# Two attention layers with routed experts: twenty expert blocks started before the last batch is routed

## The chip, the cores and the metric

The kernel runs on one core of one Trainium2 chip. The metric is the device time of one execution in microseconds (us); the time of a kernel is the median of its runs. Engines are named as in the profile: PE (TensorE, with its weight loads as PEld), DVE (VectorE), ACT (ScalarE), POOL (GpSimd), SP (SyncE, which here only issues DMAs; SPq is its queue).

## What is computed

The input x has 8 batches of 512 tokens of 128 numbers. Four layers follow one another: causal attention with rotary positions (16 heads, 4 key heads), a layer of experts, attention without a mask, and the same layer of experts again. "First seam" and "second seam" below mean the places where an attention layer ends and its layer of experts begins.

```python
x = x + attn_a(layernorm(x))      # causal, rotary
x = x + ffn(layernorm(x))
x = x + attn_b(layernorm(x))      # no mask
x = x + ffn(layernorm(x))

def moe_forward(x, Wg, bg, W1, b1, W2, b2):   # 8 experts, 2 for each token
    gates = softmax(x @ Wg + bg)
    _, top_idx = top_k(gates, 2)
    mask = one_hot(top_idx, E).sum(axis=-2)
    g = gates * mask
    g = g / max(sum(abs(g)), EPS)
    h = gelu(einsum('btd,edh->bteh', x, W1) + b1)
    eo = einsum('bteh,ehd->bted', h, W2) + b2
    return einsum('bte,bted->btd', g, eo)
```

## The kernel before, in words

**Attention.** For each of the 8 batches there are 4 steps of 4 heads. A step has 16 units (4 heads by 4 key tiles), and what each engine does in each unit is written out by hand as strings of short task names (`first_attention`, `second_attention`). In a unit PE makes scores into `st`, ACT turns them into exponentials (`pf` in f32 and `ph` in f16; in the second layer one unit in four has its `ph` made by a DVE cast, L677), POOL makes the rounding rest `pl` (`low_half`, L689), and PE multiplies `ph` and `pl` with the values (`pe_mix`, L367 to L372). `every_step` runs the steps; in the last ones less is prepared for a successor.

**Routing.** Each batch is routed while the next one is in attention, in tasks that begin with r: layer norm rows (`route_rows_normed`, L509), a split into two f16 halves in `send` (`route_high`, `route_low` L1071), a copy of the row for the second expert (`route_rows`, an SP DMA, L1077), a turn and the gate logits on PE (`route_turn` L1011, `route_logits` L1022), the two best experts and the free place in each expert's region on DVE (`route_dve`, tasks rK, rA to rF), places counted on PE (`route_places`), and 8 indirect DMAs on POOL (`route_send`, L1087) that scatter the rows to `slots_in` in DRAM, in one region for each expert. `m.free` holds each region's next free slot.

**The seam.** The function `ends` in each engine's attention part does what the last batch still needs, with nothing of the next layer beside it: POOL sends the last three groups of rows of batch B-2, PE turns y and multiplies it with Wo (`pe_output`, L389), DVE adds it to x, and the whole routing of batch B-1 follows, one engine after the other. Then `dve_blocks_table` builds a table of 39 blocks (expert and first slot of each), `gates_dve` the gates of all tokens, SP pads the end of each region (`pad_regions`, 8 DMAs, L1264), and, when all rows are scattered and padded, SP loads the first block.

**The blocks.** 39 blocks of 256 slots each. SP loads block b (`blocks_sp`, L1278) into one of four buffers of `xb`; PE turns it (`block_turn`, L1310) into PSUM, block by block in turn in the banks `tr` and `pj`; DVE copies it out (`keep_input`, L1408); PE makes the hidden layer (`block_up`, L1324 to L1326); ACT applies Gelu (L1381) and rounds (L1389); DVE makes the rest (`split`, L1417); PE makes the output (`block_down`, L1341, L1343); DVE keeps it (`keep_output`, L1426, L1430, into `ob`, a ring of four); POOL sends it home with two indirect DMAs (`blocks_pool`, L1454). In one loop PE does turn(b+3), up(b+2), down(b), and DVE `take_homes(b+3)`, `keep_input(b+3)`, `split(b+1)`, `keep_output(b)`. Each engine works in the order of its program; across engines only semaphores order the work. At the end the rows are loaded back (L1464) and added to x with their gates (`combine`, L1481).

## Time and profile before

| | |
|---|---|
| median of 3 runs | 1977.67 us (1975.43 to 1978.7) |
| profiled execution: time | 1968.28 us |
| profiled execution: span | 1966.5 us |
| mean granted PE clock | 0.959 |
| busy share PE / DVE / ACT / POOL | 86% / 78% / 72% / 75% |
| first layer of experts | its last block is kept at 920.8 us |
| second layer of experts | its last block is kept at 1935.5 us |

The span is that of the profiled execution, which took 1.78 us more than its span and 9.4 us less than the median of the runs. Busy shares are a mean over stages with different limits, so the seams and the block loops are read by themselves in the rows further down. In a timeline row the columns are start, duration, engine, line, operation, what it wrote from what it read, count, and in brackets the idle time before it with what ended it.

### The profile page before, as it was taken

What the parts mean: (1) busy time and instruction counts of PE and PEld (TensorE: products, weight loads), DVE (VectorE), ACT (ScalarE), POOL (GpSimd) and SP (SyncE); (2) the same over time, 40 slices, a digit from 0 to 9 for tenths busy, and PEclk for the clock granted to TensorE, in tenths of its full rate; (3) what the DMA queues carried; (4) which work ended last, traced back from release to release, by engine and by line L of the source; (5) the groups of instructions that cost most, each with busy time, mean ns of one, the idle gap of its engine ahead of it and who ended that gap; (6) DMA issues with size and microseconds to landing.
All of it is one profiled execution on the core that took longest, in us unless ns stands there. A gap on an engine that the chain in (4) does not pass through costs nothing.

```text
span 1966.5 us, 57260 instructions
## 1 busy us (share of the span) xinstructions
PE 1698.8 (86%) x20768; PEld 1217.0 (62%) x20768; DVE 1533.8 (78%) x3477; ACT 1406.8 (72%) x3156; POOL 1469.1 (75%) x1597
## 2 busy tenths in 40 slices
PE   5899889998989995696699999999999999982993
PEld 2566667676666674596255666666666666652893
DVE  5998687878787873586699797979797979773786
ACT  3787676767676773596488787878787878770892
POOL 4787888888887975376377788888888888883673
PEclk9999999999999997799799999999999999996997
DMA  5431222222122210333422222323232323212235
GB/s 165 112 84 47 56 52 53 54 54 56 50 62 53 60 47 29 83 94 94 117 67 66 69 76 66 82 60 82 60 84 59 80 67 77 71 36 59 81 96 154
DMA packets 167315, 143.26 MB, mean 73 GB/s; under 512 B 24001, under 2 KB 157889, under 8 KB 166913
## 3 DMA queue, kind: packets, MB, share of 16 engines
q1 hardware_dynamic: 149840, 114.34, 23.0%
q0 software_dynamic: 9088, 18.70, 3.1%
q10 hardware_dynamic: 8112, 6.58, 1.2%
q8 instruction: 171, 2.80, 0.6%
q14 instruction: 104, 0.84, 0.1%
HBM read 30.12 MB, written 23.15 MB: 27 GB/s over the span
## 4 chain that ended last, share of the span: by engine, by line
PE 52%; DVE 16%; POOL 14%; ACT 8%; issue 5%; DMA 3%; SPq 2%; ACTq 1%; POOLq 0%; DVEq 0%
POOL pl L689 7%; PE pj L389 6%; PE st L343 5%; PE mx L285 5%; PE st L344 5%; DVE maxes L750 4%; PE pv L1341 3%; PE pv L367 3%; PE pv L370 2%; PE pv L372 2%; DVE ph L677 2%; DVE x L1481 2%; POOL slots_in L1087 2%; PE pj L245 2%; PE pj L247 2%
## 5 line engine op out<-in xcount | busy, mean ns | idle before, releaser
L689 POOL TENSOR_TENSOR pl<-pf,ph 128x512 f16<-128x512 f32 (+3 forms) x1024 | 980.2, 982 | 251.5 <-ACT ph L472 168.9
L470 ACT ACTIVATE pf<-st 128x512 f32<-128x512 f32 (+3 forms) x1024 | 529.3, 517 | 219.1 <-PE st L347 136.3
L750 DVE TENSOR_REDUCE maxes<-mx 128x1 f16<-128x512 f32 (+3 forms) x1024 | 566.8, 582 | 48.9 <-PE mx L288 44.6
L472 ACT ACTIVATE ph<-st 128x512 f16<-128x512 f32 (+3 forms) x896 | 456.0, 509 | 0.0
L367 PE MATMUL pv<-vb,ph 128*128 128x66 f16 x3328 | 409.6, 193 | 33.3 <-POOL pl L689 30.5
L370 PE MATMUL pv<-vb,ph 128*128 128x64 f16 x3328 | 408.7, 194 | 0.0
L372 PE MATMUL pv<-vb,pl 128*128 128x66 f16 x3328 | 406.9, 192 | 0.0
L367 PEld LDWEIGHTS pv<-vb,ph 128*128 128x128 f16 x3328 | 312.0, 97 | 153.3 <-POOL pl L689 79.5
L343 PE MATMUL st<-turned,kt 128*128 128x512 f16 (+3 forms) x1024 | 349.2, 341 | 24.4 <-ACT ph L472 16.9
L285 PE MATMUL mx<-kt,turned 128*128 128x512 f16 (+3 forms) x1024 | 341.2, 342 | 14.2 <-DVE maxes L750 12.9
L344 PE MATMUL st<-turned,kt 65*128 65x512 f16 (+3 forms) x1024 | 350.7, 343 | 0.0
L370 PEld LDWEIGHTS pv<-vb,ph 128*128 128x128 f16 x3328 | 309.9, 97 | 57.3 <-issue 1.3
L372 PEld LDWEIGHTS pv<-vb,pl 128*128 128x128 f16 x3328 | 310.9, 99 | 0.0
L1454 POOL DMA_INDIRECT returned<-ob,to x156 | 166.5, 1067 | 100.9 <-issue 75.4
L1087 POOL DMA_INDIRECT slots_in<-send,slot x128 | 127.4, 995 | 44.4 <-issue 26.4
L285 PEld LDWEIGHTS mx<-kt,turned 128*128 128x128 f16 x1024 | 99.9, 98 | 77.9 <-DVE maxes L750 38.2
L343 PEld LDWEIGHTS st<-turned,kt 128*128 128x128 f16 x1024 | 99.2, 97 | 66.8 <-ACT ph L472 26.9
L826 POOL TENSOR_TENSOR el<-rope,eh 128x512 f16<-128x512 f32 (+1 forms) x96 | 112.7, 1174 | 32.1 <-ACT eh L493 30.3
L677 DVE CAST ph<-pf 128x512 f16<-128x512 f32 x128 | 98.0, 766 | 38.0 <-ACT pf L470 37.7
L344 PEld LDWEIGHTS st<-turned,kt 65*128 65x128 f16 x1024 | 99.9, 98 | 33.5
L496 ACT ACTIVATE eh<-pj 128x512 f16<-128x512 f32 x128 | 76.3, 596 | 59.2 <-PE pj L247 49.5
L701 DVE TENSOR_TENSOR y<-pv,rs 128x256 f32<-128x256 f32 x256 | 108.6, 424 | 8.8
(197 smaller groups left out, 3811.2 us busy)
## 6 DMA issues: line engine op xcount, KB each, us to landing
turned<-eh SPq DMA_DIRECT2D x256, 128.0 KB, 2.4
kt<-eh SPq DMA_DIRECT2D x320, 64.0 KB, 2.0
turned<-el SPq DMA_DIRECT2D x256, 64.0 KB, 2.1
kt<-el SPq DMA_DIRECT2D x160, 64.0 KB, 2.0
send<-slots_in SPq DMA_DIRECT2D x78, 129.0 KB
rope<-in_w_dram SPq DMA_DIRECT2D x16, 256.0 KB, 3.1
send<-send SPq DMA_DIRECT2D x16, 256.0 KB, 2.7
yt<-returned SPq DMA_DIRECT2D x12, 256.0 KB, 4.9
```

Source lines behind the costliest of these rows:

```text
L285: last = pe.matmul(m.mx[:, k % 2, 0:keys], m.qt[par][:, h, qt * P:(qt + 1) * P], m.kt[par][:, 0, hk, 0:keys], start=True, stop=not a.causa ...
L343: pe.matmul(out, m.kt[par][:, 0, hk, keys], m.qt[par][:, h, q0:T], start=True, stop=False, skip_group_check=True)
L344: last = pe.matmul(out, m.kt[par][0:HD + 1, 1, hk, keys], m.tt[par][0:HD + 1, h, q0:T], start=False, stop=not a.causal, skip_group_check=True)
L367: pe.matmul(m.pv[:, h % 2, qt, :], m.ph[:, r, q], v[:, kc, hv, 0:VW], start=first, stop=False, skip_group_check=True)
L370: pe.matmul(m.pv[:, h % 2, qt, 0:HD], m.ph[:, r, q], v[:, kc, hv, VW:VW + HD], start=False, stop=False, skip_group_check=True)
L372: last = pe.matmul(m.pv[:, h % 2, qt, :], m.pl[:, r, q], v[:, kc, hv, 0:VW], start=False, stop=(kc == NT - 1), skip_group_check=True)
L470: last = act.activation(m.pf[:, r, q0:T], m.st[:, u % 2, q0:T], ACT.Exp, scale=HD ** -0.5)
L472: last = act.activation(m.ph[:, r, q0:T], m.st[:, u % 2, q0:T], ACT.Exp, scale=HD ** -0.5)
L689: eng.tensor_tensor(m.pl[:, r, q0:T], m.pf[:, r, q0:T], m.ph[:, r, q0:T], ALU.subtract)\
L750: dve.tensor_reduce(m.maxes[:, h // 2, qt, h % 2:h % 2 + 1], m.mx[:, k % 2, 0:(qt + 1) * P if a.causal else T], AX.X, ALU.max).then_inc(s. ...
L1087: pool.indirect_dma_start(out=s.slots_in[:, :], out_offset=bass.IndirectOffsetOnAxis(ap=m.slot[:, k, t:t + 1], axis=0), in_=m.send[:, t, k ...
L1454: pool.indirect_dma_start(out=m.returned[:, :], out_offset=bass.IndirectOffsetOnAxis(ap=m.to[:, block % HOMES, k:k + 1], axis=0), in_=m.ob ...
```

## The change

It moves the routing of the last batch out of `ends` into the block loop, and lets the first 20 blocks go ahead of it.

- **Two tables.** When batches 0 to 6 are routed, at least 20 blocks of 256 slots are full whatever the last batch brings (the assertion on `FULL`). `dve_full_blocks` makes the table of those 20, in five parts that DVE does in units 3, 5, 7, 9 and 11 of the last attention step. `dve_rest_blocks` makes the table of the other 19, in three parts after blocks 7, 8 and 9. `m.free` now keeps its value after each batch.
- **Sends.** The three remaining sends of batch B-2 (task rY) are done by POOL in units 5, 8 and 9 (second layer; 3, 6 and 7 in the first) of the last step. The eight sends of batch B-1 go two at a time after blocks 7 to 10.
- **PE.** Order at the seam: turn y; turn block 0 and block 1; `pe_output` of the last batch; up of blocks 0 and 1; turn block 2; then the loop, with `route_turn` ahead of block 3, `route_logits` ahead of block 5, `route_places` ahead of block 7.
- **DVE.** At the seam: homes of blocks 0 to 2, inputs of blocks 0 and 1, then the last batch's addition to x, its statistics, input 2, split 0. In the loop rK after block 3, rA and rB after 4, rC and rD after 5, rE and rF after 6. The gates are computed after all blocks.
- **ACT.** `route_rows_normed` and `route_high` stand ahead of block 1.
- **SP.** It waits for the first table, for the copies out of `eh` and `el`, and for the scattered rows up to batch B-2. `route_rows` stands ahead of the load of block 8; two pads stand ahead of each of the loads 12 to 15, and wait for the counts of the last batch; the load of block 20 waits for all pads, all rows and the second table.
- **Memory.** The block inputs `xb` and `xbt` lie over `eh` and `el` (now one tensor `halves`), `half_out` lies over `ph`. Blocks 0 and 1 are turned in bank `tr`, all later ones in the two halves of bank `pj`, so that `block_turn` of a block now waits until the block before it has been copied out.
- The loads back of batches 4 to 7 wait for the gates.

The core of the diff:

```diff
@@ blocks_pe
-    for block in range(2):
-        block_turn(pe, m, s, block)
-        up(block)
+    pe.wait_ge(at.y_kept, Step(B - 1, STEPS - 1).count(2, 2))
+    block_turn(pe, m, s, 0)
+    block_turn(pe, m, s, 1)
+    for t in range(NT):
+        pe_output(pe, m, a, at, B - 1, t)
+    up(0)
+    up(1)
+
+    pe.wait_ge(at.x_added, B + 1)
     block_turn(pe, m, s, 2)
     for block in range(BLOCKS):
+        if block == TURN_AT:
+            route_turn(pe, m, at, B - 1)
+        if block == LOGITS_AT:
+            route_logits(pe, m, at, B - 1)
+        if block == PLACES_AT:
+            wait(pe, s.r.logit_kept, at.routed + B)
+            route_places(pe, m, at, B - 1)
         if block + 3 < BLOCKS:
             block_turn(pe, m, s, block + 3)
@@ turned_block, block_turn
-    return (m.tr16, m.pj16)[block % 2][:, 0:2 * BLOCK]
+    return (m.tr16 if block < 2 else m.pj16)[:, block % 2 * (2 * BLOCK):(block % 2 + 1) * (2 * BLOCK)]
...
-    wait(pe, s.blocks.in_kept, s.first + block - 1)
+    wait(pe, s.blocks.in_kept, s.first + block)
@@ blocks_act
-    act.wait_ge(s.table, 2)
-
+    act.wait_ge(s.table, 1)
     for block in range(BLOCKS):
         j = block % UNROLL
-        e = expert_of(act, m, block)
+        if block == NORM_AT:
+            route_rows_normed(act, m, at, B - 1)
+            route_high(act, m, at, B - 1)
@@ blocks_dve
     keep_input(0)
     keep_input(1)
+    dve_add_output(dve, m, at, B - 1)
+    dve.wait_ge(at.x_added, B + 1)
+    dve_stats(dve, m, B - 1).then_inc(at.stats, 1)
+    route_dve(dve, m, at, B - 1, "rS")
+    keep_input(2)
     split(0)
-    keep_input(2)
...
         keep_output(block)
+        for task in ROUTE_AT.get(block, ()):
+            route_dve(dve, m, at, B - 1, task)
+        if block in REST_AT:
+            dve_rest_blocks(dve, m, s, REST_AT.index(block))
@@ blocks_pool
     for block in range(BLOCKS):
+        if block == SCALE_AT:
+            route_scale(pool, m, at, B - 1)
+        if block == LOW_AT:
+            route_low(pool, m, at, B - 1)
         pool.wait_ge(s.blocks.out, s.first + block + 1)
...
+        if block >= SEND_AT:
+            for i in range(sent, min(sent + SENDS, NT * TOP)):
+                route_send(pool, m, at, g, B - 1, i)
+            sent += SENDS
@@ blocks_sp
+ROWS_AT, PADS_AT = 8, range(12, 16)
+TURN_AT, LOGITS_AT, PLACES_AT = 3, 5, 7
+ROUTE_AT = {3: ("rK",), 4: ("rA", "rB"), 5: ("rC", "rD"), 6: ("rE", "rF")}
+REST_AT = (7, 8, 9)
+SCALE_AT, LOW_AT, SEND_AT, SENDS = 0, 1, 7, 2
+NORM_AT = 1
...
+    sp.wait_ge(s.table, 1)
+    sp.wait_ge(s.r.scattered, sent_upto(at, B - 1))
     for block in range(BLOCKS):
         j = block % UNROLL
+        if block == ROWS_AT:
+            route_rows(sp, m, at, B - 1)
+        if block in PADS_AT:
+            pad_regions(sp, m, s, range(2 * (block - PADS_AT.start), 2 * (block - PADS_AT.start) + 2))
+        if block == FULL:
+            sp.wait_ge(s.blocks.padded, (s.turn + 1) * (16 * EXPERTS))
+            sp.wait_ge(s.r.scattered, (s.turn + 1) * (16 * TILES * TOP))
+            sp.wait_ge(s.table, 3)
```

The new functions that it calls: `dve_full_blocks` is 24 small DVE operations and two copies, each waiting for the one before it, on up to 128 x 300 numbers; `dve_rest_blocks` is 21 such operations and two copies, on up to 128 x 285 numbers.

## Rows read from the trace of the kernel before

**Rows 1.** Chain in order of time at the two seams: start us, us, what.

```profile
757.31 8.91 PE pj L389 x64
...
1773.88 7.42 PE pj L389 x64
...
1806.08 5.44 DMA slots_in<-send,slot
```

**Rows 2.** Windows: busy us of each engine (instructions), granted clock, DMA share, GB/s.

```profile
1748.00:1771.00 23.00, 17.01 (x237) 10.15 (x237) 9.25 (x14) 15.04 (x28) 21.52 (x21) 0.93 0.03 10
1774.00:1818.00 44.00, 10.06 (x98) 9.22 (x99) 15.25 (x61) 2.69 (x6) 13.29 (x17) 0.62 0.31 62
1840.00:1900.00 60.00, 60.00 (x677) 55.22 (x675) 52.12 (x126) 54.75 (x127) 46.98 (x43) 1.00 0.34 95
```

**Rows 3.** DVE timeline: first block kept after each seam.

```profile
814.48 0.42 DVE L1430 SCALAR_TENSOR_TENSOR ob<-pv,xn 128x256 f32<-128x256 f32 x1
...
1829.17 0.42 DVE L1430 SCALAR_TENSOR_TENSOR ob<-pv,xn 128x256 f32<-128x256 f32 x1
```

**Rows 4.** POOL timeline: last sends inside attention; returned rows in the block loop.

```profile
754.90 0.96 POOL L1087 DMA_INDIRECT slots_in<-send,slot  x1 [0.30 <-issue]
...
1772.24 0.96 POOL L1087 DMA_INDIRECT slots_in<-send,slot  x1 [0.30 <-issue]
...
915.92 0.95 POOL L1454 DMA_INDIRECT returned<-ob,to  x1 [0.30 <-issue]
...
1850.77 1.29 POOL L1454 DMA_INDIRECT returned<-ob,to  x1 [0.30 <-issue]
```

**Rows 5.** Landing of the sends (L1087) at 753 to 760 us, and at 1795 to 1808 us.

```profile
DMA to landing us min/median/max: 2.3/2.4/2.4
...
DMA to landing us min/median/max: 3.9/5.1/5.6
```

**Rows 6.** SP timeline, second seam: the pads, and the first loads of blocks.

```profile
1797.32 8.82 SPq L1264 DMA_DIRECT2D slots_in<-nothing  x8
...
1812.34 18.19 SPq L1278 DMA_DIRECT2D send<-slots_in  x9
```

**Rows 7.** PE timeline, second seam: turn of block 0, first up's start, up of block 2.

```profile
1814.70 0.58 PE L1310 MATMUL tr<-ident,send 128*128 128x128 f16 x4 [19.83 <-issue]
1817.66 0.39 PE L1324 MATMUL st<-y,w 128*128 128x256 f16 x1 [2.37 <-DVE y L1408]
...
1825.76 0.28 PE L1324 MATMUL st<-y,w 128*128 128x256 f16 x1 [2.14 <-DVE y L1408]
```

**Rows 8.** ACT timeline: last batch's norm and rounding, and the Gelu table's load.

```profile
1785.40 1.65 ACT L509 ACTIVATE rope<-x,shift,rstd 128x128 f32<-128x128 f32 x4 [11.57 <-POOL shift L656]
1787.08 0.63 ACT L1050 ACTIVATE send<-rope 128x512 f16<-128x512 f32 x1
...
1820.51 1.28 ACT L1381 ACT_TABLE_LOAD   x1 [19.07 <-PE st L1326]
```

**Rows 9.** DVE timeline: routing and table of the last batch, and one operation beside POOL.

```profile
1742.39 0.86 DVE L1172 TENSOR_TENSOR t<-t,one 128x32 f32<-128x32 f32 x1
...
1790.15 0.69 DVE L1128 COPY rope<-tr 128x1024 f16<-128x1024 f16 x1 [6.80 <-PE tr L1011]
...
1795.66 0.19 DVE L1172 TENSOR_TENSOR t<-t,one 128x32 f32<-128x32 f32 x1
...
1797.84 0.45 DVE L1241 TENSOR_TENSOR kt<-block_no,count 128x273 f32<-128x273 f32 x1
```

**Rows 10.** DVE timeline, end: first and last gate operation, last block kept, first combine.

```profile
1800.57 0.42 DVE L1200 TENSOR_TENSOR rope<-rope,best 128x256 f32<-128x256 f32 x1
...
1805.45 0.23 DVE L1212 TENSOR_TENSOR gate<-gate,gate_sum 128x64 f32<-128x64 f32 x1
...
1935.08 0.42 DVE L1430 SCALAR_TENSOR_TENSOR ob<-pv,xn 128x256 f32<-128x256 f32 x1
1945.75 9.13 DVE L1481 SCALAR_TENSOR_TENSOR x<-yt,gate,x 128x128 f32<-128x128 f32 x32 [10.25 <-DMA yt<-returned]
```

More of the change, by code:

```diff
@@ L447, in ends @@
             pe_turn_y(pe, m, s, last, p)
-        for t in range(NT):
-            pe_output(pe, m, a, s, B - 1, t)
-        wait(pe, s.y_kept, last.count(2, 2))
-        route_turn(pe, m, s, B - 1)
-        wait(pe, s.r.kept, s.routed + B)
-        route_logits(pe, m, s, B - 1)
-        wait(pe, s.r.logit_kept, s.routed + B)
-        route_places(pe, m, s, B - 1)
     every_step(pe, lambda st, **k: pe_step(pe, m, a, s, st, **k), ends)
@@ L1258, in pad_regions @@
-def pad_regions(sp, m, s):
-    sp.wait_ge(s.table, 1)
-    for e in range(EXPERTS):
+    link(dve.tensor_tensor(m.gate[:, :, :], m.gate[:, :, :], total.unsqueeze(1).to_broadcast([P, TOP, TILES]), ALU.mult))
+GATED = REST_STEPS[2] + 7 + 11
+def pad_regions(sp, m, s, experts):
+    sp.wait_ge(s.table, 2)
+    for e in experts:
         rows = BLOCK if e + 1 < EXPERTS else 2 * BLOCK
@@ L1579, in build @@
         m.first_home = sb("first_home", [P, TOP, NT], F32)
-        m.free = sb("free", [P, EXPERTS], F32)
+        m.free = sb("free", [P, B + 1, EXPERTS], F32)
+        m.tokens, m.full, m.begun, m.first, m.blocks, m.block_first, m.base = (
+            sb(name, [P, 2, EXPERTS], F32)
+            for name in ("tokens", "full", "begun", "first", "blocks", "block_first", "base"))
+        m.upto_block = sb("upto_block", [P, ENTRIES], F32)
+        m.skipped = sb("skipped", [P, ENTRIES - 1], F32)
         m.best = sb("best", [P, TOP, TILES], F32)
@@ L1644, in build @@
             s.blocks, s.turn, s.first = blocks, turn, turn * BLOCKS
+            attention["ab"[turn]][1].experts = s
             s.r = route
```

252 lines of the change are left out of this document (157 added, 95 removed).

## The prediction

> **What bounds the kernel now.** I read the page first, then the chain of waits in order of time, then windows over both seams and over the block loop, then each engine's timeline at the seams. In attention and in the block loop PE is close to full: in the second layer's loop it is busy for 60.00 of 60 us at full clock, with DVE at 52.12 and ACT at 54.75 [rows 2]. The two places where nothing is full are the seams. From the last output projection's start to the first up of the second layer, 44 us, PE is busy for 10.06 us, and 7.42 of these are the projection itself [rows 1, 2]. The reader should see there one chain: projection, addition, norm, rounding, turn, logits, choice, places, scatter, load, turn. The first block is kept at 814.90 in the first layer and at 1829.59 in the second [rows 3].
>
> The loop's price: 39 blocks, the first kept at 1829.59 and the last at 1935.50 [rows 3, 10], so (1935.50 - 1829.59) / 38 = 2.79 us a block with the faster last ones, and 2.86 in the middle (POOL's first issue of a block at 1850.77 has its like every 2.86 us). At 2.86 us DVE is idle for 0.37 us of a block (7.88 of 60 us over 21 blocks) and ACT for 0.25 [rows 2]. All 78 blocks still run, so the change can only gain at the seams and lose in the loops and in the last steps.
>
> **The start of the blocks.** The last send that must now land is the second rX, issued at 754.90 and 1772.24 [rows 4]. Three rY sends now stand ahead of it in the last step. POOL is busy for 21.52 of 23 us there [rows 2] and a send takes 0.96 + 0.30 us [rows 4], so they cost 3.8 us less the little idle time: I take 3.4. Both ends: nothing if they fall into the waits for ACT, 3.8 if none does. The send then lands 2.4 us after its issue as at 753 to 760 us; in the crowd after 1795 it was up to 5.6 [rows 5], and I take 2.4 because again only few are out. SP issues its first load 0.8 us after the landing (1806.08 + 5.44 = 1811.52, load at 1812.34) and PE turns the block 2.4 us later, at 1814.70 [rows 1, 6, 7]. Two turns and the load between them: 1.7 us (one turn 0.58 at the lower clock).
>
> PE has no other work meanwhile: `pe_output`, which started at 757.31 and 1773.88, now stands behind both turns. It starts at 754.90 + 3.4 + 2.4 + 0.8 + 2.4 + 1.7 = 765.6 and at 1772.24 + 10.7 = 1782.9. It took 7.42 us at full clock, 8.91 at the first seam, and would be 14.8 at 1.2 GHz throughout; the turns of four at 1814.70 took 0.58 us after an idle stretch, in a stretch of mean clock 0.62 [rows 1, 2, 7]. After some 6 us without work I take 10. So it ends at 775.6 and 1792.9.
>
> From there to the first kept block: up 0 and its hand-over 1.5 us (12 matmuls of 0.11), and before from the table load at 1820.51 to 1829.59 it took 9.1 us [rows 3, 8]. In these PE waited for the third input copy, behind split 0, until 1825.76 [rows 7]; that order is now turned round, worth about 2.1 us. 1.5 + 9.1 - 2.1 = 8.5. The first block is kept at 784.1 and 1801.4, against 814.9 and 1829.6: gains of 30.8 and 28.2 us, together **59.0**. DVE's addition, statistics and moments (2 us) lie beside up 0 and up 1, and cost nothing as long as ACT's table load and Gelu are later, which they are by 2 us.
>
> **What the loops lose, for each layer.**
> - ACT's norm and rounding ahead of block 1: 1.65 + 0.63 = **2.3 us** [rows 8], at a point where PE waits for Gelu. Nothing hides it; ACT's later slack doesn't give it back, since PE is the bound again by then.
> - DVE, loops 3 to 9. The routing tasks took 1790.15 to 1796.27 less two waits, 4.9 us. The second table is 21 linked operations; one of 273 numbers takes 0.45, a small one 0.19 to 0.2 [rows 9], so 1.6 + 1.3 + 3.15 = 6.0. Of 10.9 us, 7 blocks times 0.37 are idle time, and PE's queue has about 1.2 us of work ahead of a late DVE: 10.9 - 2.6 - 1.2 = **7.1**. Nothing hides it: DVE is next to full.
> - SP. The wait for the counts, ahead of load 12, ends after block 7 is kept. Eight pads took 8.82 us [rows 6], so two 2.2; with a load (0.9 to issue, 2.4 to land) block 12 is there 5.5 us after that point. PE wants it 2 us after block 7 is kept, and DVE's own delay there moves this by 2 or so. Behind it are the loads 13 to 15. I take **2.0**; bounds 0 (DVE is the later one anyway) and 4.6 (pads' data ahead of the load in the queue).
> - POOL. Eight sends of 1.27 us are 10.1 us, in four blocks. A pair of returned rows takes 2.5 us (915.92 and its neighbours run back to back at 1.26), so 0.33 of a block is free. What DVE stretches there gives POOL 5 us, and an output may land about 2.3 us later before the ring of four stops DVE. I take **0.5**; bounds 0 and 6.4 (10.1 less 4 x 0.33 less 2.3).
> - PE's own 8 turns, 12 and 8 small matmuls: 1.3 us, mostly while DVE is late; **0.5**. Turning in one bank costs nothing: turn(b+3) now also waits for the copy of block b+2, which stands early in DVE's loop before and has 2.6 us of PE's work between; the up(b+2) that follows on PE needs that copy anyway, so even where DVE is late it is at most the turn's own 0.2 us.
> - The first table inside the last step, 24 links, 7.8 us bare. DVE is idle for 13.8 of 23 us there [rows 2]. **1.0**, for casts and norms that come late; bounds 0 and 3.
>
> One operation shows what a link costs beside POOL's rests: 0.86 us at 1742.39, against 0.19 for the same line at 1795.66, when POOL only issues sends [rows 9]. The Trainium skill has a rule for this (SBUF — State Buffer, Who interferes with whom): a DVE instruction with two SBUF inputs and a GpSimd one that reads SBUF block each other fully, and the first to issue wins. The row agrees for the side of DVE; if POOL lost each link's time too, some 15 links of 0.3 us would put up to 4.5 us on the last step of each layer, and the total below would be 7 us less. The same section says that DVE's two-port copies keep GpSimd from writing descriptors. The first issue of a block's pair reads 1.29 us beside the copies and 0.95 without [rows 4], but its start also holds the wait for the output, so this row can't tell it.
>
> The sum is 2.3 + 7.1 + 2.0 + 0.5 + 0.5 + 1.0 = 13.4 a layer, **26.8** for both.
>
> **The gates** go behind the blocks: 1800.57 to 1805.68, 5.1 us, with an Exp table load of 1.28 more. They lie between the last kept block, 1935.50, and the first combine, 1945.75 [rows 10], 10.3 us that the last sends and loads back take. So they are hidden, with some 3.9 us to spare; without that cover they would cost 6.4 us in each layer. The loads of batches 4 to 7 come later than that on SP. The pads, 8.8 us on SP, lay beside the scatter and are no gain of their own.
>
> **The sum.** 59.0 - 26.8 = 32.2 us. The span goes from 1966.5 to 1934.3, the profiled execution from 1968.3 to 1936.1. The median of the runs stood 9.4 us above that execution; with the same distance it is 1977.7 - 32.2 = **1945.5 us**, 1.6% less.
>
> **The rivals.**
> - *The queues add up* (A). The terms of the loop overlap in my sum. If POOL, SP and DVE stop PE at different blocks, each layer pays up to 4.6 for SP and 6.4 for POOL instead of 2.5 together, 8.5 more: 32.2 - 17.0 = 15.2, so 1962. For it: no queue has more than 0.37 us free in a block. Against it: a stretched loop gives time to all.
> - *The loops swallow the work* (B). The rY sends fall into POOL's waits, ACT's and SP's terms vanish under DVE's: 3.4 + 2.0 + 1.0 a layer back, 12.8 in all: 1933. For it: POOL waits for ACT in the first layer's last step. Against it: POOL ends the chain there.
> - *The lower clock in the loop* (C), the side slower than before. PE is full at 2.4 GHz; if the waits in the loop bring it down to 1.2, a block costs 2.86 us more. From 32.2 / 2.86 = 11 blocks in both layers together the gain is gone; with blocks 3 to 16 in each, 28, it is 1978 - 32 + 80 = 2026. Against it: between 1748 and 1771 PE is busy for 74% with a mean clock of 0.93 [rows 2], and the loop would be above that.
> - *No early start* (D). Block 0 needs the first table, 24 links in a stretch that DVE reaches only as it is paced by PE. If they are all stretched as at 1742.39, 24 links take up to 16 us, more than the idle 13.8, and the norm of the last heads and with it y come late. Were it as late as the old routing, the time is 1975 to 1978.
>
> **How the numbers follow.** Forecast 0.50 (1938 to 1953), A 0.22, B 0.18, C 0.05, D 0.05. The range takes in A and B and the bounds of the terms: 1930 to 1963. What a measurement of this kernel can tell from no change is about 0.2%, 4 us. Only C is slower, at 0.05; D is half the same, half faster: faster 0.92, same 0.03, slower 0.05.
>
> **What the profile after would show.** The start: the last rX send at about 758 and 1776, the first load's turn at 764 and 1781, the projection behind it in about 10 us, the first block kept at 784 and 1801 on the old time scale. The ACT term: 5 us instead of 2.9 between the first and the second kept block. DVE: no idle time in loops 4 to 10 and PE waiting for the input or the rest. SP: PE or DVE waiting for a load at block 12. POOL: DVE's output waiting for a sent buffer at blocks 11 to 15. The last step: DVE operations of the table between the norms, POOL's rests later by 3 us. The gates: over before the first combine. It would be wrong if the clock stays low in the loop, if the first table comes after 761, or if a wait at block 20 shows.

## The result, and the profile after

The changed kernel takes 1955.88 us (median of 4 runs, 1952.73 to 1956.65), the kernel before 1976.55 us beside it (4 runs, 1971.09 to 1978.7). The ratio is 0.9909, with an interval of 0.9886 to 0.9931: 0.9% faster. 32.2 us were forecast, the medians give 20.7, and the two profiled executions 1968.28 and 1956.65, which is 11.6 (their spans are 1966.5 and 1954.7). The interval holds 13.6 to 22.5 us. So the sign and the kind of gain came, and a good third of its size did not. The time forecast was 1945.5 us; 1955.88 lies outside the narrower band of 1938 to 1953 that was given to the forecast itself, and inside the whole range of 1930 to 1963.

The head of the page after, busy time of each engine:

```profile
span 1954.7 us, 57334 instructions
...
PE 1710.6 (88%) x20768; PEld 1222.1 (63%) x20768; DVE 1564.0 (80%) x3535; ACT 1408.8 (72%) x3157; POOL 1473.4 (75%) x1599
```

The windows over the seams, over the end of the last attention step of layer 2, and over 15 us of the first layer's loop. The columns are those of [rows 2]; the first row is the first layer's seam, the second answers to the row from 1774, the third is the same stretch as before:

```profile
774.00:818.00 44.00, 36.99 (x392) 32.28 (x391) 28.87 (x89) 30.50 (x70) 19.16 (x21) 1.00 0.17 48
1775.00:1819.00 44.00, 32.67 (x320) 29.09 (x321) 21.13 (x60) 23.75 (x55) 14.17 (x16) 0.89 0.22 57
1748.00:1771.00 23.00, 14.23 (x188) 8.35 (x188) 21.61 (x32) 11.20 (x21) 20.08 (x19) 0.85 0.05 16
815.00:820.00 5.00, 2.80 (x28) 2.35 (x28) 4.76 (x15) 3.38 (x8) 3.04 (x4) 1.00 0.29 84
820.00:825.00 5.00, 2.21 (x12) 1.49 (x13) 2.93 (x10) 0.00 (x0) 3.91 (x4) 0.72 0.58 135
825.00:830.00 5.00, 5.00 (x36) 4.03 (x35) 1.12 (x3) 2.61 (x6) 1.92 (x2) 0.60 0.60 172
```

The first layer's seam in the kernel before:

```profile
774.00:818.00 44.00, 15.12 (x144) 12.28 (x145) 20.59 (x70) 11.85 (x26) 9.79 (x10) 0.61 0.34 74
```

In 44 us at the second seam PE worked for 10.06 us before and works for 32.67 now, at the first for 15.12 and 36.99. That is the gain, and it is there in both layers. The third row is the first cost: DVE was busy for 9.25 us of 23 before, now for 21.61. The last three rows are the second: in the middle of the loop, where PE is full in the kernel before (60.00 of 60 us [rows 2]), it stands still for 5.0 of the 10 us from 815 to 825, and then works at a granted clock of 0.60, which is 1.2 GHz for most of these 5 us.

The chain of the first seam (start us, us, what) and DVE's first kept blocks, which answer to [rows 1, 3]:

```profile
760.53 2.52 DMA slots_in<-send,slot
...
766.89 2.22 DMA halves<-slots_in
...
770.35 9.18 PE pj L389 x64
...
795.85 1.17 POOL send L1064
...
819.35 2.93 DMA halves<-slots_in
...
918.77 2.23 DMA returned<-ob,to
```

```profile
791.23 0.42 DVE L1546 SCALAR_TENSOR_TENSOR ob<-pv,ph 128x256 f32<-128x256 f32 x1
793.63 0.42 DVE L1546 SCALAR_TENSOR_TENSOR ob<-pv,ph 128x256 f32<-128x256 f32 x1
```

The first block was kept at 814.90 and is kept at about 791.7, with 30.8 us forecast and 23.3 come. The chain names the next places: POOL's rounding of the low half (`route_low`, L1064), a load in the middle of the loop, and the last returned row.

I laid both traces over each other by marks that both have. Here "bare" is 2.86 us a block. The first and the last row say how much longer a stretch became, the others how long it is:

| stretch | forecast | layer 1 | layer 2 |
|---|---|---|---|
| last step, last copy of row maxima to last copy of y, longer by | 4.4 | 3.6 | 6.1 |
| last rX send to the projection's start | 7.3 | 9.6 | 9.0 |
| the projection | 10 | 9.4 | 9.0 |
| its end to the second kept block | 13.7 | 14.5 | 14.4 |
| second to eleventh kept block (1 to 10), over bare | 10.1 | 15.4 | 13.6 |
| of it blocks 2 to 3 | | 2.1 | 2.2 |
| of it blocks 3 to 8 | | 3.9 | 3.9 |
| of it blocks 8 to 10 | | 9.3 | 7.4 |
| last kept block to the last issue of a returned row, longer by | 0 | 1.8 | 2.1 |

(Blocks are numbered from 0. The forecasts: 3.4 + 1.0; 2.4 + 0.8 + 2.4 + 1.7; 10; 8.5 + 2.3 + 2.86; 7.1 + 2.0 + 0.5 + 0.5.) The differences add up to -0.8 + 2.3 - 0.6 + 0.8 + 5.3 + 1.8 = 8.8 us in the first layer and 1.7 + 1.7 - 1.0 + 0.7 + 3.5 + 2.1 = 8.7 in the second. 32.2 - 17.5 leaves 14.7 us, which lies inside the measured interval. The two executions differ by 11.8 in span. A copy of y ahead of the first changed instruction is already 1.9 us late (727.92 instead of 725.99), and from the first layer's last issue of a returned row to the last step of the second attention 1.2 us more go. Those 3 us I count as differences between two executions; their cause is open. In the twelve kept traces the last row maximum of the first attention, up to which all the kernels are the same, ends anywhere between 733.7 and 740.8 us.

### The profile page after: what moved, and what is told of

It reads as the page before. It is cut to its first block, busy times and chain, and to the rows that moved or that the text cites. A ratio compares the mean times of both kernels' runs of the same rounds, so it can differ in the third digit from the quotient of the medians.

```text
span 1954.7 us, 57334 instructions
## 1 busy us (share of the span) xinstructions
PE 1710.6 (88%) x20768; PEld 1222.1 (63%) x20768; DVE 1564.0 (80%) x3535; ACT 1408.8 (72%) x3157; POOL 1473.4 (75%) x1599
## 4 chain that ended last, share of the span: by engine, by line
PE 42%; POOL 20%; DVE 16%; issue 8%; ACT 8%; DMA 3%; SPq 2%; ACTq 1%; DVEq 0%; POOLq 0%
POOL pl L679 7%; PE pj L389 6%; POOL returned L1583 6%; PE st L343 5%; PE mx L285 5%; PE st L344 5%; DVE maxes L740 4%; PE pv L367 3%; PE pv L370 2%; PE pv L372 2%; DVE ph L667 2%; DVE x L1617 2%; PE pj L245 2%; POOL slots_in L1080 2%; PE pj L247 2%
## 5 line engine op out<-in xcount | busy, mean ns | idle before, releaser
L285 PE MATMUL mx<-kt,turned 128*128 128x512 f16 (+3 forms) x1024 | 341.5, 343 | 14.4 <-DVE maxes L740 12.9
L813 POOL TENSOR_TENSOR halves<-rope,halves 128x512 f16<-128x512 f32 (+1 forms) x96 | 112.6, 1173 | 31.8 <-ACT halves L485 30.1
L667 DVE CAST ph<-pf 128x512 f16<-128x512 f32 x128 | 98.0, 766 | 30.3 <-ACT pf L462 29.9
L488 ACT ACTIVATE halves<-pj 128x512 f16<-128x512 f32 x128 | 76.3, 596 | 59.3 <-PE pj L247 49.4
```

The source lines that it names most:

```text
L285: last = pe.matmul(m.mx[:, k % 2, 0:keys], m.qt[par][:, h, qt * P:(qt + 1) * P], m.kt[par][:, 0, hk, 0:keys], start=True, stop=not a.causa ...
```

## The experiments

Every experiment is a small edit of the changed kernel. The kernels e1 to e4 ran beside the kernel before on one chip, e5 to e8 on a second, e9 and e10 again together. The kernel before had medians of 1968.56, 1966.52 and 1965.58 us there, so ratios are what compares across groups, and the stretches of the trace are what tells the theories apart: most edits are worth 1 to 7 us, and a ratio's interval is 0.3% to 0.6% wide, 7 to 12 us.

The theory to be tested: the loss sits in five places that don't touch each other (homes ahead of copy 0, POOL's low half, pads ahead of load 12, the last step, POOL's backlog). The rivals were that one of them is behind all (the second table on DVE, or POOL's sends), or that the clock is.

**e1, the pads four blocks later.**

```diff
-ROWS_AT, PADS_AT = 8, range(12, 16)
+ROWS_AT, PADS_AT = 8, range(16, 20)
```

> Edit: the eight pads stand ahead of the loads of blocks 16 to 19 instead of 12 to 15; nothing else changes. Theory P (the pads hold SP's queue back until the counts of the last batch are there, PE stands still for 4.4 us at block 9 and then works at the lower clock): the load of block 12 lands long before PE wants it, the granted clock stays at its upper level from 820 to 830 us, and the time from the kept block 8 to the kept block 10 falls from 15.1 us (first layer) and 13.1 us (second) to about 9 (two blocks of 2.86 and the table's 3.2 us on DVE); the span is 8 to 10 us shorter for both layers. Rival D (DVE's table would hold PE there anyway): the distance stays above 12 us and the span moves by less than 4 us. Rival Q (POOL's sends are next in the queue and now stop DVE): the distance falls but blocks 11 to 15 stretch by as much.

Measured: 1947.69 us, ratio 0.9898 (0.9875 to 0.9920). The ratio is not told apart from the changed kernel's. Blocks 8 to 10 take 9.1 and 9.1 us instead of 15.1 and 13.1, as the pads' theory has it. But blocks 10 to 15 now take 15.9 and 16.0 instead of 14.3, since PE, early for once, is stopped by DVE's third part of the table. Over blocks 8 to 15 together it is 25.0 and 25.1 against 29.3 and 27.4: the pads cost 4.3 and 2.3 us there, less than the 8 to 10 for both that were expected. The second layer's 27.4 is low for a kernel with early pads (28.6, 30.3 and 29.1 in e2, e3 and e4), so its cost may be as high as 5. And POOL keeps more of a backlog to the end: up to the last issue of a returned row, 3.3 and 0.6 us of the gain are left. PE and SP of the kernel after the change, first layer, show how the pads do it:

```profile
822.32 0.61 PE L1408 MATMUL pj<-ident,halves 128*128 128x128 f16 x4 [4.36 <-DMA halves<-slots_in]
```

```profile
816.93 1.55 SPq L1338 DMA_DIRECT2D slots_in<-nothing  x2
819.35 0.40 SPq L1375 DMA_DIRECT2D halves<-slots_in  x1
```

The load of block 12 could be issued only after the counts and two pads, and PE waits for it for 4.36 us. Then the ups that follow run at the lower clock: the window 825 to 830 has 0.60. In e1, where the clock was expected to stay at its upper level, a smaller dip is left, at 827 to 832, behind a window in which PE worked for 2.75 of 5 us:

```profile
822.00:827.00 5.00, 2.75 (x30) 2.22 (x29) 4.75 (x14) 2.77 (x7) 3.78 (x5) 1.00 0.44 129
827.00:832.00 5.00, 5.00 (x38) 4.09 (x38) 3.10 (x9) 2.60 (x6) 3.79 (x4) 0.66 0.61 166
```

With PE full for 5 us at 0.60 or 0.66 it gets, by an estimate from these rows, 5 x 0.40 = 2.0 or 5 x 0.34 = 1.7 us less work done. That is part of what a wait in this loop costs, and the sum had nothing for it.

**e2, the low half ahead of block 0's return.**

```diff
-SCALE_AT, LOW_AT, SEND_AT, SENDS = 0, 1, 7, 2
+SCALE_AT, LOW_AT, SEND_AT, SENDS = 0, 0, 7, 2
```

> Edit: POOL makes the low half of the last batch's rows (route_low) before it waits for block 0, not after it has sent block 0. Theory L (PE's turn of the last batch ahead of block 3 waits for POOL, which is in its queue behind block 0): the distance from the kept block 2 to the kept block 3 falls from 5.0 us to about 3.3, 1.7 us a layer, 3.4 us in the span. Rival: the low half ends as late, since it waits for ACT's rounding; the distance stays at 5.0 and the span as it is. If the time gained there only makes DVE the later one in the blocks that follow, the sum over blocks 2 to 8 shows it: 23.2 us with no gain.

Measured: 1949.53 us, ratio 0.9914 (0.9884 to 0.9944). Blocks 2 to 3 take 3.3 and 3.3 us instead of 5.0 and 5.1, and blocks 2 to 8 take 21.5 instead of 23.2 and 23.3. So 1.7 us are won where the wait stood, and they are still there at block 8. At the wait for load 12, which this edit leaves in place, 0.2 and 1.2 us of them go: blocks 8 to 15 take 29.5 and 28.6. PE and POOL of the kernel after, POOL's queue ahead of the low half:

```profile
797.07 0.62 PE L1004 MATMUL tr<-ident,send 128*128 128x128 f16 x8 [1.18 <-POOL send L1064]
```

```profile
792.47 1.15 POOL L1583 DMA_INDIRECT returned<-ob,to  x1 [8.86 <-DVE ob L1546]
793.93 0.95 POOL L1583 DMA_INDIRECT returned<-ob,to  x1 [0.30 <-issue]
...
795.85 1.16 POOL L1064 TENSOR_TENSOR send<-rope,send 128x512 f16<-128x512 f32 x1
```

POOL stood idle for 8.86 us ahead of block 0's two issues, did them, and only then the low half, for which PE's `route_turn` was waiting. In e2 it is done at 779.13, in the idle time:

```profile
779.13 1.16 POOL L1064 TENSOR_TENSOR send<-rope,send 128x512 f16<-128x512 f32 x1 [3.17 <-ACT send L1043]
```

The whole time shows no difference to the changed kernel (0.9914 and 0.9909), as 3.4 us are below what the ratios can tell.

**e3, the projection ahead of the turns.**

```diff
-    block_turn(pe, m, s, 0)
-    block_turn(pe, m, s, 1)
     for t in range(NT):
         pe_output(pe, m, a, at, B - 1, t)
+    block_turn(pe, m, s, 0)
+    block_turn(pe, m, s, 1)
```

> Edit: on PE the last output projection comes before the turns of blocks 0 and 1, as it did before the change, while the first loads are under way. Theory O (in the changed kernel PE stands still from the turn of y to the first block, 4.6 us, and the projection of 9.1 us then lies whole on the path): the projection starts at about 762.5 and 1774.5, takes 7.5 to 9 us, the turns follow at 770 to 771.5 without waiting, and the first block is kept 7 to 9 us earlier in each layer, so 14 to 18 us off the span, less what the pads then take back, since they wait for DVE's counts and not for the clock: at least 12 us. Rival C (the projection there runs at the lower clock, 14.8 us, as PE has just waited): 2 to 3 us a layer, 5 us in all. Rival A (the addition and the last batch's norm now come before the input copies are used and ACT's norm delays Gelu more): no gain beyond 4 us.

Measured: 1944.59 us, ratio 0.9890 (0.9866 to 0.9914). From the last send to the second kept block it takes 27.4 and 29.2 us instead of 33.5 and 32.4: 6.1 and 3.2 gained, where 7 to 9 were expected. In the second layer the projection starts 1.0 us later behind the send than in the first, and runs 9.9 us instead of 9.0. PE of e3:

```profile
757.80 9.01 PE L389 MATMUL pj<-woa,yt 128*128 128x128 f32 x64 [0.78 <-ACT yt L520]
766.65 0.39 PE L1408 MATMUL tr<-ident,halves 128*128 128x128 f16 x4
```

The projection fills the time in which the send and the load are under way, and the turn starts as soon as it ends (766.65), with the block long there. The order of the change leaves this work standing behind a wait.

**e4, DVE's homes one by one.**

```diff
-    for block in range(3):
-        take_homes(block)
+    take_homes(0)
     keep_input(0)
+    take_homes(1)
     keep_input(1)
+    take_homes(2)
```

> Edit: DVE copies block 0 out as soon as its homes are made, then the homes and the copy of block 1, then the homes of block 2. Theory T (the turn of block 1 waits for the copy of block 0, by the new rule of one bank for two blocks, and that copy stood behind the homes, and so the load, of block 2): PE's turn of block 1 starts 1.2 us after that of block 0 instead of 3.0 and 2.7 us, the projection starts 1.5 us earlier, and the span is 3 us shorter. Rival: the load of block 1 is what PE waits for, and nothing moves.

Measured: 1950.9 us, ratio 0.9925 (0.9898 to 0.9953). Turn 1 follows turn 0 by 1.2 us instead of 3.0 and 2.7, and the way from the last send to the second kept block is 31.3 and 31.1: shorter by 2.2 and 1.3 us. DVE after the change, and PE of e4:

```profile
769.13 0.16 DVE L1516 TENSOR_TENSOR to<-halves,dump 128x2 uint32<-128x2 f32 x1 [1.01 <-DMA halves<-slots_in]
769.21 0.42 DVE L1524 COPY halves<-tr 128x512 f16<-128x512 f16 x1
```

```profile
761.47 0.58 PE L1408 MATMUL tr<-ident,halves 128*128 128x128 f16 x4 [4.39 <-DMA halves<-slots_in]
762.69 0.61 PE L1408 MATMUL tr<-ident,halves 128*128 128x128 f16 x4 [0.64 <-DMA halves<-slots_in]
```

Turn 0 of the changed kernel had started at 766.79, but its copy comes at 769.21: DVE first waits for the third block's load, for homes that nobody needs yet. With blocks turned in one bank, turn 1 waits for that copy, and the projection stands behind turn 1.

**e5, the second table spread out**, with the pads as in e1.

```diff
-ROWS_AT, PADS_AT = 8, range(12, 16)
+ROWS_AT, PADS_AT = 8, range(16, 20)
...
-REST_AT = (7, 8, 9)
+REST_AT = (7, 10, 13)
```

> Edit: pads at the loads 16 to 19 as in e1, and the three parts of the second table after blocks 7, 10 and 13 instead of 7, 8 and 9. Theory S (a stretch of the loop costs what DVE has above its 0.37 us of idle time a block and above some 1.2 us that PE has queued ahead, once for each part that stands alone): from kept block 7 to kept block 15 e1 took 28.9 us against 22.8 bare; with the parts apart it takes 25 to 26, and the granted clock doesn't fall between them. Rival F (every link costs its time wherever it stands): 28 to 29 us as in e1. Rival W (the table now comes so late that the load of block 20 waits): the distance from block 15 to block 20 rises above 14.3 us.

Measured: 1947.38 us, ratio 0.9899 (0.9875 to 0.9923). Blocks 8 to 10 take the bare 5.8 us, but blocks 10 to 15 take 18.8 and 19.0; over 8 to 15 it is 24.6 and 24.8 against 25.0 and 25.1 in e1. From block 7 to 15 it is 28.6 and 28.8, where 25 to 26 was expected and 28 to 29 was the rival's figure (every link costs its time wherever it stands). Spreading the links moves the loss and doesn't remove it, so the links' bunching is not its cause. DVE and PE of e5 behind block 13, where the third part now stands, show what stops the loop:

```profile
833.52 0.45 DVE L1195 TENSOR_TENSOR rope<-block_no,upto_block 128x285 f32<-128x285 f32 x1
...
836.63 0.43 DVE L1524 COPY halves<-pj 128x512 f16<-128x512 f16 x1
...
837.21 0.38 PE L1408 MATMUL pj<-ident,halves 128*128 128x128 f16 x4 [1.77 <-DVE halves L1524]
...
841.93 0.42 DVE L1542 SCALAR_TENSOR_TENSOR ph<-pv,b 128x256 f32<-128x256 f32 x1 [1.28 <-DMA returned<-ob,to]
```

The third part takes DVE from 833.52 to the next block's work at 836.6, 3 us, and PE waits 1.77 us for the copy behind it. Only then comes the wait of the last line, for a buffer of the output ring, which comes free when POOL has sent the block that is in it. Block by block (both layers): 0.8 us over the bare 2.86 behind the second part, 2.6 behind the third, and 0.9 and 1.2 in the block after it.

**e6, one send after each block instead of two.**

```diff
-SCALE_AT, LOW_AT, SEND_AT, SENDS = 0, 1, 7, 2
+SCALE_AT, LOW_AT, SEND_AT, SENDS = 0, 1, 7, 1
```

> Edit in the changed kernel: the last batch's eight sends go one after each of the blocks 7 to 14, not two after each of 7 to 10. The last issue of a returned row came 4.05 us after the last kept block before the change and 5.9 and 6.2 us after it since. Theory B (POOL has no free time in the full loop: a pair of issues takes the block's whole 2.85 us beside DVE's work, so a backlog stays until the end): the lag at the end stays at 5.9 us or more, and the sum over blocks 10 to 15 grows by 1 to 3 us where DVE now waits for a returned buffer. Rival F (0.33 us a block are free, as the fast last pairs of 2.53 us say): the backlog is gone by block 38 and the lag at the end is 4.0 to 4.3 us.

Measured: 1972.97 us, ratio 1.0035 (1.0018 to 1.0052), slower than before the change, which neither theory had. Blocks 10 to 15 grew by 1.7 us, inside the 1 to 3 expected, but DVE waited there for PE (2.1 us) and for no returned buffer. Blocks 15 to 20 take 24.7 and 25.0 us, 10.4 and 10.7 over the bare 14.3. The last of the eight sends now goes out behind block 14, and the load of block 20 has to wait for it to land. Waits of e6 between 845 and 872 us (us in total, times, longest), SP and POOL there:

```profile
PE pj L1408 <- DMA halves<-slots_in: 8.3, 1, 8.3
```

```profile
853.48 20.78 SPq L1375 DMA_DIRECT2D halves<-slots_in  x10
...
862.66 1.04 POOL L1583 DMA_INDIRECT returned<-ob,to  x1 [6.28 <-DVE ob L1546]
```

All work of the loop ran dry, POOL too (6.28 us idle). This gives the distance to the cliff that the forecast named last ("if a wait at block 20 shows"): with two sends a block it doesn't show, with one it costs 10 us a layer. It has a second reading. From block 11 to 15, one send a block in the full loop, POOL's first issue of a block falls behind the kept block from 0.8 to 2.1, 3.4, 5.0 and 5.9 us in both layers: 5.1 us for four sends of 1.27, so no part of a send found free time. After the stop POOL had caught up, and the last issue came 4.6 and 4.0 us behind the last kept block instead of 5.9 and 6.2. The tail's extra time is thus POOL's backlog. (4.0 is in the rival's range, but the stop gave it, not free time in the block.)

**e7, e1 to e5 together.**

```diff
-ROWS_AT, PADS_AT = 8, range(12, 16)
+ROWS_AT, PADS_AT = 8, range(16, 20)
...
-REST_AT = (7, 8, 9)
-SCALE_AT, LOW_AT, SEND_AT, SENDS = 0, 1, 7, 2
+REST_AT = (7, 10, 13)
+SCALE_AT, LOW_AT, SEND_AT, SENDS = 0, 0, 7, 2
```

and the two orders of e3 and e4.

> Edit: e1 to e5 together: output projection first, DVE copies block 0 and 1 as soon as they can, low half first on POOL, pads at 16 to 19, table parts after 7, 10 and 13. If each removes its own wait: e3 took 6.1 and 3.2 us off the distance from the last send to kept block 1, e4 2.2 and 1.3 (these no longer count where the projection is already ahead), e2 1.8 us off blocks 2 to 8, e1 6.0 and 4.0 off blocks 8 to 10, e5 some 3 more. Sum about 14 and 11 us, span near 1930, 1.3% less than the changed kernel. Rival (one wait hides another, above all POOL's queue once nothing else stops the loop): less than 18 us in all, and DVE waits for returned rows between blocks 10 and 16.

Measured: 1937.04 us, ratio 0.9845 (0.9823 to 0.9866). From the last send to the second kept block 29.1 and 28.9 us, blocks 2 to 8 in 21.5, blocks 8 to 15 in 24.1 and 25.0. The gains add up only in part. The ratio fell from the changed kernel's 0.9909 by 0.0064, which is about 13 us, where the sum of the parts was 25 and the rival's figure less than 18. 29.1 is no better than e3 alone (27.4), as e3 and e4 remove the same wait, and this projection ran 9.8 us instead of 9.0.

**e8, e7 with the three rY sends back behind the last step.**

```diff
+    def ends(last):
+        for i in range(NT * TOP - sum(slot.count("rY") for slot in a.pool), NT * TOP):
+            route_send(pool, m, s, g, B - 2, i)
...
```

with the branch of `pool_step` that sent them in the last step taken out.

> Edit: e7 with the three rY sends of the last but one batch back behind the last attention step, as before the change. Theory R (POOL ends the last step, so three sends of 1.27 us inside it cost their full time: the last rX send came 5.6 and 4.9 us later in the changed kernel after its neighbours' shift of 2.0 and -4.9): y and with it the projection come 3 to 4 us earlier in each layer, while the first load is as late as in e7; since the projection of 8 to 9 us hides that load, kept block 1 comes 3 to 4 us earlier, 6 to 8 us in the span. Rival (the first load, which waits for the last of these sends, is then later than the projection's end): less than 2 us a layer.

Measured: 1932.51 us, ratio 0.9821 (0.9803 to 0.9839). This is the lowest ratio of the study (e7's and e10's intervals overlap with it); it beats the kernel before by 34 us, and the changed one with intervals that don't touch (0.9886 is that one's lower end). From the last row maximum to the second kept block it is 2.5 and 1.5 us shorter than e7, where 3 to 4 was expected and less than 2 was the rival's. The last step's distance goes from 19.39 and 28.61 (after the change) to 16.53 and 27.04, against 15.75 and 22.54 before. So the sends cost 2.9 and 1.6 us, and the rest, 0.8 and 4.5, is put down to the first table by subtraction, as no run left the table out. The first layer's split is not firm: e10, with the same last step, takes 18.27 and 27.04, which would make it 1.1 for the sends and 2.5 for the table. The window 820 to 825 of e8 shows PE at work for all of it, where the changed kernel had 2.21:

```profile
820.00:825.00 5.00, 5.00 (x60) 4.61 (x59) 4.04 (x10) 4.51 (x11) 3.97 (x4) 1.00 0.71 184
```

**e9, e8 with the first table in later units.**

```diff
-FULL_TABLE = (3, 5, 7, 9, 11)
+FULL_TABLE = (11, 12, 13, 14, 15)
```

> Edit: e8 with the five parts of the first table in units 11 to 15 of the last attention step instead of 3, 5, 7, 9 and 11. Measured so far, from the last copy of row maxima to the last copy of turned y: 15.8 us (first layer) and 22.5 us (second) before the change, 19.4 and 28.6 in the changed kernel, 16.5 and 27.0 with the sends out of the step (e8). Theory K (the 24 linked operations collide with POOL's rests and hold back the DVE casts of the second layer, so they cost 4.5 us there and 0.8 us in the first, which has no casts): behind the last cast (unit 10) the distance in the second layer falls to 23 to 25 us. What is gained may be lost again if the table, some 8 us, is then later than the first load could be: the turn of block 0 would wait for it. Then the span stays within 3 us of e8's 1934.8. Rival (the operations cost their time wherever they stand): 27 us stays.

Measured: 1938.45 us, ratio 0.9866 (0.9849 to 0.9882), slower than e8. The last step's distance is 19.77 and 28.86, where 23 to 25 was expected for the second layer: missed. But the trace shows both halves of it. From the last row maximum to the end of POOL's last rest the second layer's step takes 20.67 us before the change, 23.98 in e8 and 20.91 in e9: with no table ahead of the casts, POOL's stretch is back where it was, and POOL waits 0.75 us for casts, as before the change, and not 3.73 as in e8. What is gained there goes behind it. POOL's last three rests and DVE's last norm in e9:

```profile
1744.69 3.62 POOL L679 TENSOR_TENSOR pl<-pf,ph 128x512 f16<-128x512 f32 x3 [0.37 <-DVE ph L667]
```

```profile
1755.12 0.42 DVE L691 TENSOR_TENSOR y<-pv,rs 128x256 f32<-128x256 f32 x1
```

The last norm ends 7.2 us after the last rest (1755.54 and 1748.31), where it is 1.6 in e8, as DVE does the rest of the table first. So the collision with the casts is what the table costs in the second layer as long as it stands early, and late it costs as much by holding up the norms.

**e10, e8 with the second table close together again.**

```diff
-REST_AT = (7, 10, 13)
+REST_AT = (7, 8, 9)
```

> Edit: e8 with the three parts of the second table after blocks 7, 8 and 9 again, pads still at 16 to 19. In e1 (parts close) the way from kept block 8 to kept block 15 took 25.0 and 25.1 us, in e5 (parts apart) 24.6 and 24.8, in e8 24.7 and 25.5, against 20.0 bare. Theory B (POOL's eight sends set this stretch: POOL is busy without a gap there, so where DVE's links stand makes no difference): 24.5 to 26 us again, span within 2 us of e8. Rival S (DVE's links set it and the parts apart used DVE's idle time): 27 us or more, since e8 has taken nothing else away there.

Measured: 1934.01 us, ratio 0.9832 (0.9815 to 0.9849). Blocks 8 to 15 take 25.1 and 25.1 us, against 24.7 and 25.5 in e8. So with the pads away the stretch has one length, about 5 us over the bare 20.0, wherever DVE's links stand. The expectation read this as POOL's doing: eight sends of 1.26 us are 10.1 us that it must find room for. The trace of e10 shows something else:

```profile
813.79 0.45 DVE L1195 TENSOR_TENSOR rope<-block_no,upto_block 128x285 f32<-128x285 f32 x1
...
816.95 0.41 DVE L1524 COPY halves<-pj 128x512 f16<-128x512 f16 x1
```

```profile
817.51 0.38 PE L1408 MATMUL pj<-ident,halves 128*128 128x128 f16 x4 [1.72 <-DVE halves L1524]
```

Between blocks 8 and 15 DVE never waits for a returned buffer in e1 and e10. PE waits for the copy behind the third part, 1.7 us as in e5 (1.77). The blocks' excess follows the parts. Behind block 8, where the second part stands, it is 0.8 us, behind block 9 (third part) 2.6, and 1.7 in the block after, 5.1 in all. In e5 and e8 the 0.8 and the 2.6 have moved to blocks 10 and 13 with the parts. So it is the rival that e5 named, a link costs its time wherever it stands, that fits e1, e5, e8 and e10 block by block. POOL takes part only in the block behind the third part, where DVE waits 1.3 us for a buffer in the first layer of e5 and e8, and 2.1 us for PE in e10. No run left the table or the sends out, so this is read from the traces and not proved by a run.

POOL's price comes later. Its first issue is 5.6 us behind the kept block in most blocks of e5, e7 and e8, against 3.4 in the changed kernel, and DVE waits for buffers of the ring again and again up to the end, 3.4 and 6.9 us in the two layers of e8. Blocks 20 to 38 take 49.8 and 50.8 us there, against 48.8 before.

## Why the prediction was right, and where its steps failed

**The early start** was right in kind. The projection begins 9.6 and 9.0 us after the last send with 7.3 forecast, takes 9.4 and 9.0 with 10 forecast, and the second kept block comes 14.5 and 14.4 us after its end, with 13.7 forecast. That last figure is right in part by luck. The first kept block was to come 8.5 us after the projection and comes after 12.1 and 11.9, and the second was to follow in 5.2 us (2.86 and ACT's 2.3) and follows in 2.4 and 2.5. ACT and DVE of the kernel after:

```profile
784.74 1.65 ACT L501 ACTIVATE rope<-x,shift,rstd 128x128 f32<-128x128 f32 x4
```

```profile
789.22 1.29 DVE L1533 TENSOR_TENSOR turned<-pf,turned 128x512 f16<-128x512 f32 x2 [3.14 <-ACT turned L1505]
```

DVE keeps block 0 only behind the split of block 1, which waits for ACT's Gelu of block 1 and so for the norm ahead of it: ACT's term falls ahead of the first kept block, and the forecast put it behind. The 2.1 us for the turned order of copy and split came only in part, since from ACT's table load to the first kept block it takes 10.7 us and 9.3 follow from the terms (9.1 - 2.1 + 2.3). The cost of the lower clock at the projection was rightly sized.

**"Turning in one bank costs nothing"** failed. I had the loop in mind, where it holds, and priced blocks 0 and 1 by two turns and a load, 1.7 us. There, turn 1 waits for copy 0, and DVE has put the homes of three blocks ahead of it; e4 measures 2.2 and 1.3 us. The diff had both lines in it.

**The low half** was missing. I priced ACT's part of the last batch's routing and left POOL's (`LOW_AT` 1, behind block 0's return), for which `route_turn` on PE waits. It costs 1.7 us in each layer (e2), in the stretch from block 2 to 3.

**SP's term** was mis-sized: 2.0 us forecast, 4.3 and 2.3 measured (e1), with 0 to 4.6 as bounds. I said that DVE's own delay would cover a part; what I left out is that PE works at a granted clock of 0.60 for 5 us behind the stop (first layer).

**DVE, POOL and PE in the loop**, 7.1 + 0.5 + 0.5 = 8.1 forecast. With the pads away the trace has 3.9 from block 3 to 8 and 5.0 from 8 to 15, 8.9 in all. The sum was near, and so was its ground: DVE's links set the length, those of the routing from block 3 to 8 and those of the second table behind it, and where the table stands makes no difference (e5, e10). What failed is POOL's sign, DVE waiting for a sent buffer at blocks 11 to 15: in the changed kernel DVE waits for none in either loop.

**"0.33 of a block is free" on POOL** failed, and with it the claim that the tail costs nothing. I took 2.5 us for a pair of issues from the end of the layer [rows 4]. In the full loop a pair takes the whole block, and e6 shows a send's full time added to the lag block by block. POOL of the kernel after:

```profile
847.13 1.29 POOL L1583 DMA_INDIRECT returned<-ob,to  x1 [0.30 <-issue]
848.73 0.96 POOL L1583 DMA_INDIRECT returned<-ob,to  x1 [0.31 <-issue]
849.99 1.28 POOL L1583 DMA_INDIRECT returned<-ob,to  x1 [0.30 <-issue]
...
918.77 0.95 POOL L1583 DMA_INDIRECT returned<-ob,to  x1 [0.31 <-issue]
```

1.29 + 0.31 + 0.96 + 0.30 = 2.86 us: the starts at 847.13 and 849.99 are exactly one block apart. Nothing is idle but the issue gaps, so a backlog once there stays: POOL's first issue is 3.4 us behind the kept block from block 11 to block 33, and this is paid behind the last one, 1.8 and 2.1 us more than before. How much of a backlog the eight sends leave differs: in e3, where the stretches around them are of another length, the lag is 1.2 us from block 12 on (2.1 later), and the tail is 0.6 and 0.9 over the kernel before. e6, where POOL caught up in a long stop, has 0.6 and 0.

**The last step**, 3.4 + 1.0 forecast. The sends cost 2.9 and 1.6 (e8), less than I took. By subtraction the table costs 0.8 in the first layer and 4.5 in the second, where the bound was 3. DVE and POOL of the kernel after:

```profile
1758.35 3.96 DVE L1249 SCALAR_TENSOR_TENSOR base<-full,base 128x8 f32<-128x8 f32 x1
...
1764.27 1.95 DVE L1197 TENSOR_TENSOR rope<-rope,next_expert 128x300 f32<-128x300 f32 x1
...
1766.75 0.43 DVE L667 CAST ph<-pf 128x512 f16<-128x512 f32 x1
```

```profile
1758.91 3.37 POOL L679 TENSOR_TENSOR pl<-pf,ph 128x512 f16<-128x512 f32 x3
...
1767.26 3.53 POOL L679 TENSOR_TENSOR pl<-pf,ph 128x512 f16<-128x512 f32 x3 [1.38 <-DVE ph L667]
```

An operation on 8 numbers a partition takes 3.96 us and ends with POOL's three rests (1758.91 + 3.37 = 1762.28, against 1758.35 + 3.96 = 1762.31). It starts 0.56 us ahead of the first of them, beside a send; the same operation beside sends alone takes 0.17 us in e9. The next cast stands behind the stretched links, and POOL, the bound of this stretch, then waits 1.38 us for it. I had priced the wait of one link and taken it as covered by DVE's idle time. It isn't covered when a cast is next in DVE's queue: in e8 POOL waits 3.73 us for casts in this step against 0.75 before, and in e9, with no table ahead of the casts, 0.75 again.

The prediction had up to 4.5 us for this step too, if POOL lost each link's time. The second layer has that size, but not in that way, so the agreement is luck: POOL's 15 rests there sum to 17.75 us against 17.60 before, and POOL loses its time by waiting for casts. By the Trainium skill (SBUF — State Buffer, Who interferes with whom) a DVE instruction with two SBUF inputs contends with a GpSimd one that reads SBUF, and the order of issue decides who waits. The trace agrees that DVE's is held up (3.96 us), but not on the order: by the starts of the records it was the first here, and it ended last.

**The gates** are hidden, as forecast. DVE at the end of the kernel after, which answers to [rows 10]:

```profile
1920.96 0.42 DVE L1546 SCALAR_TENSOR_TENSOR ob<-pv,ph 128x256 f32<-128x256 f32 x1
...
1926.16 0.23 DVE L1326 TENSOR_TENSOR gate<-gate,gate_sum 128x64 f32<-128x64 f32 x1
...
1933.69 2.32 DVE L1617 SCALAR_TENSOR_TENSOR x<-yt,gate,x 128x128 f32<-128x128 f32 x8 [7.31 <-DMA yt<-returned]
```

They end at 1926.39, and the first combine waits 7.31 us more for rows. The time to spare is 7.3 us instead of 3.9: 2.1 because the returned rows come later, the rest because the gates took 5.0 us and not 6.4.

**The rivals.** A (the queues add up) is what happened in part: 15.2 us was its gain, and the terms measured here give 14.7, though from other terms than it named, so the nearness is luck. Its SP end was reached (4.3 of 4.6 in layer 1), its POOL end was not. B did not come: the sends cost up to what was taken, and ACT's and SP's terms did not vanish (its 12.8 us add up the sends, SP and the first table; ACT's 2.3, which it names, is not in them). C is seen only locally, by an estimate from the windows two to three microseconds at 820 to 830 us; the mean granted clock of the execution is 0.964. D did not come: block 0 was never late for its table (done at 759.3 and 1771.0, ahead of the last send). Its stretched links did, and are in the last step's 4.5 us.

## What to carry to other kernels

When work is moved into a loop in which PE, DVE and ACT are full, add its terms queue by queue and ask of each whether anything there ever gives time back: a queue at 2.86 of 2.86 us a block keeps every backlog until the end. When a stage is split, price the share of every engine in it, the small one that waits behind another engine's long wait first (POOL's low half, DVE's homes), and keep long work that needs nothing new ahead of a wait for a transfer. An early start brings what it promises only once these places are mended: here the change gave 0.9%, and the same change with its orders mended and three sends back behind the last step 1.8%. Small chained operations in a full loop cost their own time wherever they are put: spreading the second table out won nothing.

## What the runs showed of the hardware that was not expected

- POOL's indirect issues alternate between 0.95 and 1.29 us in the full loop and take 0.95 to 1.09 at its end. A pair takes the same 2.86 us whether POOL is 1.2 us behind DVE (before, layer 2) or 3.4 us behind it (after). Whether the longer one is held up by DVE's copies or by something else of the loop, none of these runs tells.
- A link of a chain on DVE with two inputs in SBUF can be held up by several POOL operations in a row, 3.96 us for 8 numbers a partition, not only by the one that is running. POOL's three took 1.12 us each (3.37 / 3) there, no longer than one alone at 1.16 to 1.22, so the wait was DVE's alone. In e9, where this operation stands beside sends and not beside rests, it takes 0.17 us.
- A stop of PE of 4.4 us inside a stretch that was at full clock was followed by 5 us at a granted clock of 0.60, during which PE was busy throughout. e1, with PE at work for 2.75 of the 5 us ahead, still had 0.66 over 827 to 832.
